# Layers' one-hots written as bytes by ScalarE, and the edge weights' Relu in PSUM by ScalarE

**Profile.** How to read it: one execution, slowest core, us unless ns; L and a number is a source line. 1 busy time by engine, 2 the same in 40 slices (tenths; PEclk the granted TensorE clock), 3 DMA queues, 4 the chain that set the end, 5 groups by cost and what they waited for, 6 DMA issues and landing times.

```text
span 3201.0 us, 72253 instructions
## 1 busy us (share of the span) xinstructions
PE 2757.9 (86%) x18947; PEld 2208.1 (69%) x18947; DVE 3015.7 (94%) x5571; ACT 2656.9 (83%) x4544; POOL 2243.9 (70%) x2359
## 2 busy tenths in 40 slices
PE   5788877888699999999978888888888888888887
PEld 3666666666477777777757777777776777777776
DVE  5999999998799999999979999999998999999998
ACT  4888888888388888888868888888887888888887
POOL 4777777776377777777747777777766777777774
PEclk7999999999799999999989999999998999999999
DMA  7554444444122222222222222222222222222221
GB/s 174 130 134 135 135 135 131 131 135 135 45 64 65 69 64 64 69 65 64 64 54 64 64 69 65 64 65 69 64 52 66 67 67 64 64 70 65 64 66 42
DMA packets 262920, 262.28 MB, mean 82 GB/s; under 512 B 60712, under 2 KB 185048, under 8 KB 262628
## 3 DMA queue, kind: packets, MB, share of 16 engines
q1 hardware_dynamic: 186836, 205.94, 21.4%
q0 software_dynamic: 75488, 54.16, 9.9%
q10 hardware_dynamic: 560, 1.81, 0.1%
HBM read 219.51 MB, written 42.15 MB: 82 GB/s over the span
## 4 chain that ended last, share of the span: by engine, by line
DVE 51%; issue 14%; DVEq 5%; ACT 2%; PE 2%; POOL 1%; DMA 0%; ACTq 0%
DVE msg L473 20%; DVE prod L438 15%; DVE spread L508 8%; DVE onehot L492 3%; DVE rest L479 2%; ACT parts L723 1%; DVE x_masked L527 1%; DVE q L498 1%; DVEq L435 1%; POOL xg L308 1%; DVEq L432 1%; PE acc L915 1%; DVEq L506 1%; DVEq L498 1%; DVEq L646 1%
## 5 line engine op out<-in xcount | busy, mean ns | idle before, releaser
L308 POOL DMA_INDIRECT xg<-node_table,idx_src x1764 | 1666.6, 945 | 711.8 <-issue 455.9
L915 PE MATMUL acc<-onehot,spread 128*128 128x392 bf16 x9408 | 1656.6, 333 | 90.1 <-DVE spread L508 89.4
L915 PEld LDWEIGHTS acc<-onehot,spread 128*128 128x128 bf16 x9408 | 1340.4, 146 | 344.4 <-DVE spread L508 100.7
L700 ACT ACTIVATE dist<-iota,neg_hi 128x392 bf16<-128x392 f16 x2646 | 1394.0, 607 | 0.0
L707 ACT ACTIVATE onehot<-dist 128x2744 bf16<-128x2744 bf16 (+1 forms) x392 | 944.6, 2410 | 33.4 <-PE acc L915 0.3
L473 DVE TENSOR_REDUCE msg<-prod 128x128 f32<-128x2048 f32 (+1 forms) x392 | 786.5, 2006 | 0.0
L508 DVE TENSOR_TENSOR spread<-q,parts 128x1024 bf16<-128x1024 bf16 x1176 | 736.9, 681 | 1.4 <-ACT parts L718 1.4
L438 DVE SCALAR_TENSOR_TENSOR prod<-w_ps,xg 128x512 f32<-128x512 f32 x1176 | 727.4, 679 | 5.5 <-DMA xg<-node_table,idx_src 5.5
L308 POOL DMA_INDIRECT yg<-y_table,idx_dst x588 | 575.2, 978 | 214.6 <-issue 175.6
L855 PE MATMUL w_ps<-w_now,ea 112*128 112x256 bf16 x2352 | 362.9, 278 | 208.1 <-DVE prod L438 208.1
L868 PE MATMUL cnt<-cols_now,tab_parts 98*128 98x256 bf16 x3528 | 441.8, 276 | 7.7 <-ACT xg L792 7.7
(11 more groups left out here) (121 smaller groups left out, 1097.6 us busy)
## 6 DMA issues: line engine op xcount, KB each, us to landing
cols_now<-one_hot_columns SPq DMA_DIRECT2D x294, 196.0 KB
ea<-edge_parts SPq DMA_DIRECT2D x294, 192.0 KB
xg<-node_table,idx_src POOLq DMA_INDIRECT x1764
lo_all<-lo_rows SPq DMA_DIRECT2D x394, 64.0 KB
one_hot_columns<-cols_new SPq DMA_DIRECT2D x50, 392.0 KB
hi_all<-hi_rows SPq DMA_DIRECT2D x50, 196.0 KB
yg<-y_table,idx_dst POOLq DMA_INDIRECT x588
edge_parts<-yh SPq DMA_DIRECT2D x147, 64.0 KB
```

Source lines behind the costliest of these rows:

```text
L308: pool.indirect_dma_start(out=to[:, b, t * width:(t + 1) * width], out_offset=None, in_=rows, in_offset=bass.IndirectOffsetOnAxis(ap=idx[w ...
L700: ins = nc.scalar.activation(dist[:, t - first, :], iota[:], ACT.Abs, bias=neg_hi[:, bass.ds(local * G + t, 1)])
L915: last = nc.tensor.matmul(acc[:, 0:HI], columns_of[:, :, t], onehot[:, b, t, :], start=False, stop=end and n == 2 and t == G - 1)
```

**Old kernel.**

- time before, median of 3 (lowest, highest): 3205.87 us (3203.23, 3209.11)
- profiled execution: time, span: 3203.06 us, 3201.0 us
- busy in the span: DVE: 3015.7 us (94%)
- PE (matmul): 2757.9 us (86%)
- ACT: 2656.9 us (83%)
- POOL: 2243.9 us (70%)
- mean granted PE clock (1 is full): 0.974
- the chain that ended last: DVE / issue / PE / ACT: 51% / 14% / 2% / 2%

**Task.**

```python
w = relu(edge_attr @ Wn + bn).reshape(E, 16, 16)          # E = 100000
msg = einsum('ei,eio->eo', x[src], w)
sums = segment_sum(msg, dst, n_nodes)
cnt = segment_sum(ones(E), dst, n_nodes)
h = sums / maximum(cnt, 1) + x @ Wr + b
```

**Change tried.** In the layers ACT makes the one-hots of all eight tiles, each in one instruction: `Abs_reciprocal_sqrt(8 * iota + bias)`, where the bias is -8 * hi + 2^-12, so that a match gives 64 and any other column less than 1. The output is written as an unsigned byte into the high byte of each bf16 of `onehot`, whose low bytes are cleared once; 64 in the high byte is the bf16 value 2.0, and the scale of the counts takes the factor of two out again. ACT also does the Relu of the weights, in place in PSUM, one instruction for each half (four tiles). DVE no longer makes a one-hot in the layers, and its products of a half are one plain multiplication of 128 x 1024 in place of two of 128 x 512.

```diff
-FIRST_ACT_TILE = (2, 1)
+FIRST_ACT_TILE = 2
+STEP, AT_MATCH = 8.0, 2.0 ** -12
+MATCHED = 2.0
...
+        high_byte = onehot[:].bitcast(mybir.dt.uint8).rearrange("p b t (n two) -> p b t n two", two=2)[:, :, :, :, 1]
...
-                dve.wait_ge(S["w_done"], upto(g - GROUPS, 2, h + 1))
-                for k in range(2):
-                    t = h * HALF + k * 2
-                    ins = nc.vector.scalar_tensor_tensor(
-                        out=prod[:, b, :].rearrange("p (o x) -> p o x", o=F)[:, :, t * F:(t + 2) * F],
-                        in0=w_ps[h][:, k * 512:(k + 1) * 512].rearrange("p (o x) -> p o x", o=F), scalar=0.0,
-                        in1=xg[:, b, t * F:(t + 2) * F].unsqueeze(1).broadcast_to([P, F, 2 * F]),
-                        op0=ALU.max, op1=ALU.mult)
-                ins.then_inc(S["prod_done"], 1)
+                dve.wait_ge(S["relu_done"], upto(g - GROUPS, 2, h + 1))
+                nc.vector.tensor_tensor(
+                    prod[:, b, :].rearrange("p (o h k x) -> p h k o x", o=F, h=2, k=2)[:, h],
+                    w_ps[h][:].rearrange("p (k o x) -> p k o x", k=2, o=F),
+                    xg[:, b, h * HALF * F:(h + 1) * HALF * F].rearrange("p (k x) -> p k x", k=2)
+                    .unsqueeze(2).broadcast_to([P, 2, F, 2 * F]), ALU.mult).then_inc(S["prod_done"], 1)
...
-                one_hots(g, local, b, range(FIRST_ACT_TILE[1]))
...
-            split_hi("dst")
-            dve.sem_inc(S["hi_dst_ready"], 1)
+            split_hi("dst", STEP, AT_MATCH)
+            nc.vector.memset(onehot[:], 0.0).then_inc(S["hi_dst_ready"], 1)
...
+            nc.scalar.preload_act_table(ACT.Abs_reciprocal_sqrt)
+
+            def matches(g, local, b):
+
+                act.wait_ge(S["oh_act"], upto(g, 1, 0))
+                act.wait_ge(S["scat_done"], upto(g, 1, 0) - 1)
+                for t in range(G):
+                    ins = nc.scalar.activation(high_byte[:, b, t], iota[:], ACT.Abs_reciprocal_sqrt, scale=STEP,
+                                               bias=neg_hi[:, bass.ds(local * G + t, 1)])
+                ins.then_inc(S["oh_act"], 1)
...
+            def rectify(g):
+
+                for h in range(2):
+                    act.wait_ge(S["w_done"], upto(g - GROUPS, 2, h + 1))
+                    nc.scalar.activation(w_ps[h][:], w_ps[h][:], ACT.Relu).then_inc(S["relu_done"], 1)
...
             def layer_group(k, g, local, b, behind=True, ahead=True):
                 if behind:
                     copy_high(g - 1, 1 - b, msg, S["red_done"], upto(g, 1, 0))
                     copy_mid(g - 1, 1 - b)
-                one_hots(g, local, b, FIRST_ACT_TILE[1])
+                matches(g, local, b)
...
                 if ahead:
+                    rectify(g + 1)
                     copy_x(g + 1, 1 - b)
```

More of the change, by code:

```diff
@@ L140, in gnn_kernel @@
         whi, wmid, wlow = (w_split[:, n * LAYERS * FF:(n + 1) * LAYERS * FF] for n in range(3))
-        dist = sb("dist", [P, G, HI], bf16)
+        dist = sb("dist", [P, G - FIRST_ACT_TILE, HI], bf16)
+        high_byte = onehot[:].bitcast(mybir.dt.uint8).rearrange("p b t (n two) -> p b t n two", two=2)[:, :, :, :, 1]
         x0_t = sb("x0_t", [P, HI])
@@ L184, in gnn_kernel @@
             rstd_ready ln_ready rows_ln rows_tr x2_ready h_ready h_tr tab_ready rc_chain root_mm cnt_mm
-            scaled x_n_in last_in w_y_in w_y_ready hi_src_ready hi_dst_ready masks_made mask_placed ea0_copied x_mm x_mask_done y_row_mm out_done
+            scaled relu_done x_n_in last_in w_y_in w_y_ready hi_src_ready hi_dst_ready masks_made mask_placed ea0_copied x_mm x_mask_done y_row_mm out_done
             hi_ready hi_out hi_in lo_ready cols_made cols_out fetch_mm src_masked x_selected x_copied select_made
@@ L399, in mask_x, with split_hi @@
                     in1=w_ps[0][:, b * 512:b * 512 + N_FETCH[b] * P].rearrange("p (t e) -> p t e", e=P), op0=ALU.is_equal, op1=ALU.mult).then_inc(S["x_mask_done"], 1)
-            def split_hi(k):
+            def split_hi(k, step, at_match):
                 link(nc.vector.tensor_scalar(tmp_i[:], idx[k][:, 0:TILES], 3, None, ALU.arith_shift_right))
                 link(nc.vector.tensor_copy(hi_f[:], tmp_i[:]))
-                link(nc.vector.tensor_scalar(neg_hi[:], hi_f[:], -1.0, None, ALU.mult))
+                link(nc.vector.tensor_scalar(neg_hi[:], hi_f[:], -step, at_match, ALU.mult, ALU.add))
             dve.wait_ge(S["idx_src_in"], 16)
-            split_hi("src")
+            split_hi("src", 1.0, 0.0)
             dve.wait_ge(S["idx_dst_in"], 16)
@@ L548, in first_group @@
                     low_part(g - 1, 1 - b)
-                one_hots(g, g, b, range(FIRST_ACT_TILE[0]))
+                one_hots(g, g, b, range(FIRST_ACT_TILE))
                 if behind:
@@ L658, in _ @@
                     dve.wait_ge(S["cnt_mm"], 1)
-                    nc.vector.tensor_scalar(rc_t[:], w_ps[1][:, 0:HI], float(F), 1.0, ALU.mult, ALU.max).then_inc(S["rc_chain"], 1)
+                    nc.vector.tensor_scalar(rc_t[:], w_ps[1][:, 0:HI], float(F), MATCHED, ALU.mult, ALU.max).then_inc(S["rc_chain"], 1)
                     dve.wait_ge(S["rc_chain"], 2)
@@ L674, in _ @@
         def _(act):
-            for n, k in (("oh_act", 2), ("hi_part", 2), ("mid_part", 2), ("silu_done", 2)):
+            for n, k in (("oh_act", 2), ("hi_part", 2), ("mid_part", 2), ("silu_done", 2), ("relu_done", 4)):
                 act.sem_inc(S[n], k)
@@ L742, in between @@
                         nc.scalar.activation(ym[:], ys[:], ACT.Copy).then_inc(S["y_mid"], 1)
-                one_hots(g, g, b, FIRST_ACT_TILE[0], between)
+                one_hots(g, g, b, FIRST_ACT_TILE, between)
                 silu(g, b)
@@ L816, in _ @@
                 nc.scalar.activation(tab_parts[:, 1, :], tab_rest[:], ACT.Copy).then_inc(S["tab_mid"], 1)
+                rectify(l * GROUPS + GROUPS)
                 copy_x(l * GROUPS + GROUPS, 0)
@@ L827, in _ @@
                 nc.scalar.activation(tab_n[:], q1[0:QUARTER, :], ACT.Copy).then_inc(S["tab_ready"], 1)
+            nc.scalar.preload_act_table(ACT.Sqrt)
             layer_norm()
@@ L901, in scatter @@
             def scatter(g, local, b, k, end=False):
-                pe.wait_ge(S["oh_dve"], upto(g, 1, 1))
+                if k == 0:
+                    pe.wait_ge(S["oh_dve"], upto(g, 1, 1))
                 pe.wait_ge(S["oh_act"], upto(g, 1, 1))
```

**Outcome.** The kernel now needs 11.1% more time.

The changed kernel takes 3562.73 us (median of 4, 3556.61 to 3568.57) against 3207.49 us before (median of 4, 3203.23 to 3210.15): a ratio of 1.1109, 95% interval 1.1085 to 1.1132. It is 355 us slower. The profiled execution took 3564.1 us, its span is 3562.0 us.

A forecast was written before the change was run, and what follows sets the result against it. DVE was taken to bound the layers, PE close behind. 196 groups x 0.48 us plus 98 first-layer groups x 0.3 gave 123 us less, with a few us for memset and table loads: 3085 us, range 3040 to 3155.

The forecast's parts named there:

- The step that failed: In the layers, ACT loses 6.18 us a group and gets 6.1 to 6.6, so the parts are copied in time.
- What the prediction took for granted: In the layers, PE follows DVE to about 7.2 us a group; in the first layer it may bind.
- The slower case that was named: Byte writes or Relu in PSUM do not overlap; ACT needs 8.0 us a group, about 3280 us; slower had chance 0.09.
- The floor: In the layers, DVE's group falls to 7.3 us and sets the pace.
- DVE's own saving of 0.48 us a group: On DVE in the layers: 0.32 us from the one-hot that goes, 0.17 from two product instructions in place of four.

**Why the prediction was wrong.**

The prediction took the layers as bound by DVE, priced the new instructions, found that ACT would still end its group before DVE's reduction, and forecast 123 us less. The kernel became 355 us slower.

- **The main cause.** The changed kernel makes a ring over two groups: the scatter must free the one-hot buffer, then come ACT's eight matches (4.2 us), its two Relus (1.9 us), the copy of the parts, DVE's spread and products, PE's weights, and the next scatter from that buffer. With four one-hot buffers in place of two, and beyond that only the count mask's buffers and the loops' unrolling changed to suit, ACT's wait ahead of the matches fell from 611 us to 0 and the time from 3562.73 to 3120.34 us, 2.6% under the kernel before.
- **The step that failed** is "With 0.93 us of slack before, ACT still ends its group some tenths before DVE's reduction does". It added up ACT's work and never asked when that work may begin. Before, seven of ACT's eight one-hot instructions wrote into a buffer of ACT's own, and only the last one, of 2.49 us, needed the scatter to be done; it waited 0.3 us in the whole run. Now the first match needs it, so all 4.2 us of the matches must follow the scatter, where only the 2.49 us had to. The change also put the Relus behind the matches in ACT's order, ahead of the parts for which DVE waits. An estimate from the durations at full clock: before, the one-hots' second step, copies, spread, products, weights with selection, and scatter are 2.49 + 0.5 + 1.9 + 2.47 + 1.2 + 4.16 = 12.7 us, 6.4 a group, well under DVE's 7.8. With the matches and the Relus the ring is 4.2 + 1.9 + 0.5 + 1.9 + 2.35 + 1.2 + 4.16 = 16.2 us, 8.1 a group, and binds; with the clock held at full it took 15.9.
- **The wait alone does not cost.** With the bytes and without the Relu by ACT, ACT waited 616 us for the scatter and the kernel was still faster than before, 3144.49 us: ACT was ready 0.76 us before DVE's reduction ended. The Relus' 1.9 us use up that slack and the ring closes. The Relu alone, with the old one-hots, was slower as well (3426.15 us), but for want of room: ACT was busy for 92% of the span.
- **What the prediction took for granted** was PE's clock. It said that PE would follow to about 7.2 us a group. In the ring PE waits 1.82 and 0.52 us for the products in every second group, and the scatter behind ran partly at 1.2 GHz, half of the full 2.4: 5.0 to 6.7 us in place of 4.16. As the scatter is in the ring, that lengthens every turn. With nine matmuls of zeros put into the first of these waits, the granted clock in the layers was 1.00 in place of 0.88 and the time 3279.73 us. So of the 355 us some 283 are the clock and some 77 the ring at full clock (these two go by the 3203.05 us that the kernel before took beside these runs). The 77 has the change's own gain of 83 us already taken off it: against the kernel with four buffers, the ring costs 442 us, 283 by the clock and 159 at full clock. The clock is not a second cause: with four buffers it was 1.00 in the layers with no matmul added.
- The Trainium skill, "TensorE: Matmul & The Clock Gate", section "HAM oscillation — how this bites in real kernels", tells of a loop whose wait makes the clock fall so that each next tile starts slow. The trace agrees in kind: in the second layer the scatters alternate, 5.84 and 4.16 us, 5.64 and 4.16 us, and so on. The loop that the Trainium skill tells of has longer waits, for a DMA; here waits of 1.82 and 0.52 us for the products were enough. The same page of the Trainium skill, section "Back-to-back issue gap", gives 1/1.2 ns a column at the low clock, an estimate of 327 ns for 392 columns. The trace agrees: the weight loads in the slow part of a scatter start 0.327 us apart.
- **The slower case that was named** had ACT as the bound, at 8.0 us a group through instructions that do not overlap. They overlapped as hoped: eight matches took 4.22 us (4.2 forecast), two Relus 1.91 (1.9 to 2.4), and the products 2.35 (2.30). ACT was busy for 74% of the span. The side was foreseen with a small chance, the mechanism was not.
- **The floor was off as well.** With the ring cut, a group took 7.50 us in the later layers, not 7.3, because POOL's six gathers at 1.25 us each then set the pace. In the kernel before the same gathers were 1.25 us apart too, with a wait of some 0.6 us for the products about once a group; the sum left them out. DVE's own saving of 0.48 us a group was counted too high: the one-hot was taken at its full 0.32 us, but neighbours on DVE overlap and the next instruction started 0.23 us after it (2010.82 and 2011.05 in the trace before), and the products gave 2.47 - 2.35 = 0.12, so some 0.35 in all. Where DVE waited for nothing, a group took 7.39 us with the ring cut. Without the ring the gain was 83 us, not 123.

**What to carry to other kernels.**

When an instruction that writes a shared buffer takes the place of a chain that only ended there, note from where its wait now counts, and add up the ring: consumer, refill, all that stands behind the refill in that engine's order, and back to the consumer, divided by the number of buffers. Busy shares and sums for each engine can't show it. A wait of PE that looks harmless can slow the work behind it when the clock falls: with the wait filled, a turn took 15.9 us in place of 17.8. And before counting on a faster bound, add up the next engines, the one that only issues gathers too.

**What the runs showed of the hardware.**

PE's clock fell although its waits were short: the changed kernel, with 1.82 and 0.52 us of idling in every second group, has 0.88 in the layers, and the kernel with the Relu by ACT and the old one-hots, with 1.06 and 0.52 us ahead of a slow scatter, has 0.89 in the later ones, while the kernel before, with some 0.3 and 0.6 us in every group, has 0.99 to 1.00. More matmuls made the kernel faster: nine of zeros in every second group of the changed kernel took 283 us off. ACT's in-place Relu on 1024 f32 columns of PSUM took 987 ns, and its writes of single bytes at every second address 612 ns for 392 columns, as much as 607 ns for the old contiguous bf16 output.
